# Two transformer layers on one chip: Gelu behind the last exponential, small products on GpSimd, second-half stacks on ScalarE, and the attentions' openings in a new order

### What is the reference?

```python
sh_msa, sc_msa, g_msa, sh_mlp, sc_mlp, g_mlp = split(silu(c) @ W_ada + b_ada, 6)
h = layernorm(x) * (1 + sc_msa) + sh_msa      # layer 1: layernorm(x) * ln1_w + ln1_b inside
q, k, v = heads(h @ W_qkv + b_qkv)            # layer 1: wq, wk, wv, no bias
o = softmax(q @ k.T / sqrt(18)) @ v
x = x + g_msa * (o @ W_proj + b_proj)
h = layernorm(x) * (1 + sc_mlp) + sh_mlp      # layer 1: ln2_w, ln2_b inside
x = x + g_mlp * (gelu(h @ W_fc1 + b_fc1) @ W_fc2 + b_fc2)
```

### What was edited?

The change has these parts. (1) The Gelu of the first two chunks of the first half's hidden tile (fc1 units 0 to 2) follows directly behind the last exponential; units 3 and 4 take their Gelu on the way out of PSUM; unit 3 and the first hidden split come ahead of the last group's transposes, whose copy goes to VectorE; the fc2 blocks are in a new order, the first one ahead of the projection. (2) A dummy exponential stands before the next layer's first modulation. (3) Six small products of layer 1's modulation move from VectorE to GpSimd. (4) Two more stacks of the second half are copied by ScalarE in place of VectorE. (5) At the openings, a second q/k unit comes ahead of the second half's transposes, the second half's q/k and v steps are placed anew, and the first group's maxima are handed on one step earlier.

```diff
@@ -66,7 +66,7 @@
 ADA_PARTS = (((0, 1), (2, 3, 4, 5)), ((0, 1), (2, 3), (4, 5)))
 
 
-SEL_BY_ACT = ((1, 0, 1, 0, 1, 1, 0, 1), (1, 0, 1, 0, 1, 1, 0, 1))
+SEL_BY_ACT = ((1, 0, 1, 0, 1, 1, 0, 1), (1, 0, 1, 1, 1, 1, 1, 1))
 
 
 def pair_heads(unit, tile, lp):
@@ -124,7 +124,7 @@
 
 def heads_steps(layer):
 
-    steps = [("qk", layer, 0, 2), ("tr", 0, layer, 1), ("qk_out", layer, 0, 2), ("qk", layer, 0, 0), ("mod", 0, layer, 1)]
+    steps = [("qk", layer, 0, 2), ("qk", layer, 0, 0), ("tr", 0, layer, 1), ("qk_out", layer, 0, 2), ("mod", 0, layer, 1)]
     steps += sel_steps(layer, 0, 2) + [("qk_out", layer, 0, 0), ("split", 0, layer, 1), ("qk", layer, 0, 1)]
     steps += sel_steps(layer, 0, 0) + [("qk_out", layer, 0, 1), ("v", layer, 0), ("v_out", layer, 0)]
     steps += [("qk", layer, 1, 2)] + sel_steps(layer, 0, 1) + [("qk_out", layer, 1, 2), ("v", layer, 1), ("v_out", layer, 1)]
@@ -133,9 +133,9 @@
 
 def first_half_rest(layer):
 
-    at = [(-10, ("qk", layer, 1, 1)), (-9, ("qk_out", layer, 1, 1)), (-7, ("sel", layer, 1, 4)),
-          (-4, ("v", layer, 2)), (-3, ("v_out", layer, 2)), (-2, ("v", layer, 3)), (-1, ("v_out", layer, 3)),
-          (1, ("qk", layer, 1, 0)), (2, ("qk_out", layer, 1, 0))]
+    at = [(-8, ("qk", layer, 1, 1)), (-5, ("v", layer, 2)), (-4, ("v_out", layer, 2)), (-4, ("qk_out", layer, 1, 1)),
+          (-3, ("v", layer, 3)), (-2, ("v_out", layer, 3)), (1, ("sel", layer, 1, 4)),
+          (3, ("qk", layer, 1, 0)), (4, ("qk_out", layer, 1, 0))]
     return at + [(PER_GROUP * g + PER_GROUP + 1, ("sel", layer, 1, e)) for g, e in enumerate((5, 6, 7, 3))]
 
 
@@ -147,6 +147,9 @@
           (13, ("tr", 1, layer, 0)), (14, ("mod", 1, layer, 0)), (16, ("split", 1, layer, 0))]
     for u in range(EARLY_FC1):
         at += [(18 + 2 * u, ("fc1", layer, 0, u)), (19 + 2 * u, ("fc1_out", layer, 0, u))]
+    end = NS - EARLY_AT
+    at += [(end, ("gelu", layer, c)) for c in range(2)]
+    at += [(end + 3, ("fc1", layer, 0, 3)), (end + 3, ("fc1_out", layer, 0, 3)), (end + 4, ("hsplit", layer, 0, 0))]
     return [(EARLY_AT + t, step) for t, step in at]
 
 
@@ -155,13 +158,11 @@
     def fc2(tt, *chunks):
         return [("fc2", layer, tt, c) for c in chunks]
 
-    steps = []
-    for u in range(EARLY_FC1, PAIRS):
-        steps += [("fc1", layer, 0, u), ("fc1_out", layer, 0, u)]
-    steps += [("tro", layer, 1), ("tro_hi", layer, 1), ("tro_lo", layer, 1), ("gelu", layer, 0)]
-    steps += [("proj", layer, 2), ("hsplit", layer, 0, 0), ("proj", layer, 3), ("hsplit", layer, 0, 1), ("x1", layer, 2),
-              ("stats", 1, layer, 2), ("x1", layer, 3), ("stats", 1, layer, 3), ("aggr", 1, layer, 1), ("hsplit", layer, 0, 2)]
-    steps += fc2(0, 0, 1, 2) + [("ln", 1, layer, 1)] + fc2(1, 0) + [("tr", 1, layer, 1)] + fc2(1, 1, 2)
+    steps = [("fc1", layer, 0, 4), ("fc1_out", layer, 0, 4)]
+    steps += [("tro", layer, 1), ("hsplit", layer, 0, 1), ("tro_hi", layer, 1), ("tro_lo", layer, 1)]
+    steps += fc2(0, 0) + [("proj", layer, 2), ("hsplit", layer, 0, 2), ("proj", layer, 3), ("x1", layer, 2)]
+    steps += [("stats", 1, layer, 2), ("x1", layer, 3), ("stats", 1, layer, 3), ("aggr", 1, layer, 1)]
+    steps += fc2(1, 0) + fc2(0, 1) + fc2(1, 1) + [("ln", 1, layer, 1), ("tr", 1, layer, 1)] + fc2(0, 2) + fc2(1, 2)
     steps += [("mod", 1, layer, 1), ("split", 1, layer, 1)]
     more = layer < LAYERS - 1
     steps.append(("x2", layer, 0))
@@ -177,7 +178,7 @@
         if u in (1, 2, 4):
             steps.append(("hsplit", layer, 1, u // 2))
     if more:
-        steps.append(("mod", 0, layer + 1, 0))
+        steps += [("exp_set",), ("mod", 0, layer + 1, 0)]
     steps += fc2(2, 0, 1, 2) + [("x2", layer, 2)]
     if more:
         steps += [("split", 0, layer + 1, 0), ("stats", 0, layer + 1, 2)]
@@ -197,7 +198,10 @@
         s = t + AHEAD
         if s < NS:
             at[t].append(("s1", layer, s))
-            if s % PER_GROUP == PER_GROUP - 1:
+
+            if s == PER_GROUP:
+                at[t] += [(kind, layer, 0) for kind in ("mx", "mx_hi", "mx_lo", "mx_out")]
+            elif s > PER_GROUP and s % PER_GROUP == PER_GROUP - 1:
                 for off, kind in zip((2, 2, 3, 3), ("mx", "mx_hi", "mx_lo", "mx_out")):
                     at[t + off].append((kind, layer, s // PER_GROUP))
     for n in range(BLOCKS):
@@ -230,7 +234,7 @@
     [(-14, ("ada_row", 0, 1)), (-13, ("ada_t", 0, 1)), (-12, ("ada_gate", 0, 2)), (-11, ("ada_gate", 0, 5)),
      (-11, ("b2_gate", 0)), (-10, ("ada_load", 1, 0)), (12, ("ada_row", 1, 0)), (13, ("ada_t", 1, 0)), (13, ("ada_load", 1, 1)),
      (20, ("ada_row", 1, 1)), (21, ("ada_gate", 1, 2)), (22, ("ada_t", 1, 1)), (21, ("ada_load", 1, 2)), (28, ("ada_row", 1, 2)),
-     (29, ("ada_gate", 1, 5)), (30, ("ada_t", 1, 2)), (31, ("b2_gate", 1))],
+     (29, ("ada_gate", 1, 5)), (30, ("ada_t", 1, 2)), (14, ("ada_ln", 0)), (31, ("ada_ln", 1)), (31, ("b2_gate", 1))],
     [])
 
 STEPS = schedule()
@@ -342,7 +346,7 @@
         ada_rows = hf[:, :, :].rearrange("p k n -> p (k n)")[:, 0:CREP]
         mod_a = sb("mod_a", (P, LAYERS, 2, 3))
         mod_b = sb("mod_b", (P, LAYERS, 2, 3))
-        mod_t = sb("mod_t", (P, 3))
+        mod_t = sb("mod_t", (P, 2, 3))
         ln_wb = sb("ln_wb", (P, 4, 3))
         gate = sb("gate", (P, LAYERS, 2, C))
         gate_b2 = sb("gate_b2", (P, LAYERS, C))
@@ -781,6 +785,10 @@
                 if kind == "ada_c":
                     act.wait_ge(cond_in, 32)
                     fn(csil[:, 1, :], csil[:, 0, :], ACT.Exp, scale=-1.0).then_inc(cond_exp, 1)
+                elif kind == "exp_set":
+
+                    act.wait_ge(cond_step, 3)
+                    fn(csil[:, 1, :], csil[:, 0, :], ACT.Exp, scale=-1.0)
                 elif kind == "ada_row":
                     layer, part = args
                     n = 32 * len(ADA_PARTS[layer][part])
@@ -878,7 +886,7 @@
                         else:
                             taken_out(act, "ada_row", 0, 1)
                     fn(probs[:, n % 2, t % GROUP, :], ps[:, :], ACT.Exp, scale=SCALE).then_inc(free, 1)
-                elif kind == "o_out":
+                elif kind == "o_out" and args[1] != 2 * GROUPS - 1:
                     layer, g = args
                     G = 2 * GROUPS * layer + g
                     ps, free = bank_filled(act, "pv", layer, g)
@@ -904,14 +912,13 @@
                             taken_out(act, "ada_row", 1, 2)
                     ps, free = bank_filled(act, "fc1", layer, h, u)
                     size = HALF * (min(2 * u + 2, FT) - 2 * u)
-                    fn(uf[:, TOK * u:TOK * u + size], ps[:, 0:size], gelu[layer] if h else ACT.Copy).then_inc(free, 1)
-                elif kind == "gelu" and args[1] == 0:
-                    layer, h = args
-                    for u in range(PAIRS):
-                        taken_out(act, "fc1", layer, h, u)
-                    for c in range(3):
-                        part = uf[:, 3 * HALF * c:3 * HALF * (c + 1)]
-                        fn(part, part, gelu[layer]).then_inc(gelu_done, 1)
+                    fn(uf[:, TOK * u:TOK * u + size], ps[:, 0:size], gelu[layer] if h or u >= EARLY_FC1 else ACT.Copy).then_inc(free, 1)
+                elif kind == "gelu":
+                    layer, c = args
+                    for u in range(3 * c // 2, (3 * c + 2) // 2 + 1):
+                        taken_out(act, "fc1", layer, 0, u)
+                    part = uf[:, 3 * HALF * c:3 * HALF * (c + 1)]
+                    fn(part, part, gelu[layer]).then_inc(gelu_done, 1)
 
         @block.vector
         def _(dve):
@@ -969,17 +976,6 @@
                         last = v.tensor_scalar(dst[0:3 * TAIL, layer, norm_of, 2:3], ps[0:3 * TAIL, 2 * P + 32 * j:2 * P + 32 * j + 1],
                                                float(which), None, ALU.add)
                     last.then_inc(free, 1)
-                    if layer == 1 and part != 1:
-
-                        norm_of = part // 2
-                        taken_out(dve, "ada_t", layer, part)
-                        dve.wait_ge(ln_in, 16 * 16)
-                        a, b = mod_a[:, layer, norm_of, :], mod_b[:, layer, norm_of, :]
-                        wait(dve, ada_step, 3 * norm_of)
-                        v.tensor_tensor(mod_t[:, :], a, ln_wb[:, 2 * norm_of + 1, :], ALU.mult).then_inc(ada_step, 1)
-                        dve.wait_ge(ada_step, 3 * norm_of + 1)
-                        v.tensor_tensor(b, b, mod_t[:, :], ALU.add).then_inc(ada_step, 1)
-                        v.tensor_tensor(a, a, ln_wb[:, 2 * norm_of, :], ALU.mult).then_inc(ada_step, 1)
                 elif kind == "w_split" and args == (0, W_QKV_TAIL):
                     split_tail(dve, v, *args)
                 elif kind == "stats":
@@ -1061,6 +1057,11 @@
                     ps, free = bank_filled(dve, "mx", layer, g)
                     dve.wait_ge(mx_hi, G + 1)
```

(18 more changed lines are left out.)

### What does the profiler show before the change?

How to read it: one execution, slowest core, us unless ns; L and a number is a source line. 1 busy time by engine, 2 the same in 40 slices (tenths; PEclk the granted TensorE clock), 3 DMA queues, 4 the chain that set the end, 5 groups by cost and what they waited for, 6 DMA issues and landing times.

```text
span 321.7 us, 5584 instructions; the slowest of 8 cores (317.2 to 321.7 us)
## 1 busy us (share of the span) xinstructions
PE 267.2 (83%) x2003; PEld 205.7 (64%) x2003; DVE 192.0 (60%) x399; ACT 146.5 (46%) x287; POOL 106.5 (33%) x85
## 2 busy tenths in 40 slices
PE   0608989989799798796799977898999996978996
PEld 0208856865455575485789967685666664867896
DVE  6292654776855997401845646777888975118441
ACT  1212531366356565644314145257676756544130
POOL 5650006647872900200313000657991002003120
PEclk9999995799799999799899999999999999997999
DMA  6963002125542213000000000034200000000001
GB/s 141 282 135 87 3 1 82 28 91 124 144 138 49 55 39 88 3 2 1 0 2 0 2 0 1 2 93 109 97 3 2 3 4 1 2 0 0 19 20 39
DMA packets 11594, 15.20 MB, mean 47 GB/s; under 512 B 3168, under 2 KB 8772, under 8 KB 11568
## 3 DMA queue, kind: packets, MB, share of 16 engines
q1 hardware_dynamic: 11568, 14.85, 17.3%
HBM read 14.12 MB, written 0.59 MB: 46 GB/s over the span
## 4 chain that ended last, share of the span: by engine, by line
PE 51%; DVE 13%; issue 13%; POOL 11%; ACT 5%; DMA 4%; SPq 3%; POOLq 0%; DVEq 0%; ACTq 0%
PE ps L582 15%; PE ps L770 8%; PE ps L706 5%; PE ps L724 5%; PE ps L688 5%; POOL w_fc L1189 3%; DVE mx L1056 3%; PE ps L667 3%; PE ps L583 2%; POOL w_stage L1184 2%; PE ps L625 2%; DMA w_stage<-L_cond_b_qkv 2%; PE ps L668 2%; SPq L535 2%; DMA w_stage<-L_cond_fc_b 2%
## 5 line engine op out<-in xcount | busy, mean ns | idle before, releaser
L1056 DVE TENSOR_REDUCE mx<-ps 128x1 f32<-128x512 f32 x128 | 84.7, 685 | 31.7 <-PE ps L688 31.0
L880 ACT ACTIVATE probs<-ps 128x512 f32<-128x512 f32 x128 | 72.9, 590 | 46.4 <-PE ps L706 44.5
L706 PE MATMUL ps<-q_stack,k_stack 128*128 128x256 f32 x256 | 57.7, 311 | 3.8 <-ACT probs L880 3.2
L688 PE MATMUL ps<-k_stack,q_stack 128*128 128x512 f32 x128 | 53.9, 432 | 5.1 <-DVE mx L1056 3.7
L706 PEld LDWEIGHTS ps<-q_stack,k_stack 128*128 128x128 f32 x256 | 40.9, 192 | 19.4 <-ACT probs L880 9.1
L724 PE MATMUL ps<-probs,v_sb 128*32 128x256 f32 x512 | 36.0, 401 | 1.6 <-ACT probs L880 1.6
L770 PE MATMUL ps<-w_fc,hid 128*128 128x288 f32 x216 | 33.2, 313 | 2.2 <-DVE hid L1113 1.3
L770 PEld LDWEIGHTS ps<-w_fc,hid 128*128 128x128 f32 x216 | 31.4, 203 | 3.4 <-issue 1.4
L582 PE MATMUL ps<-hpost,w_fc 128*128 128x256 f32 x216 | 31.5, 287 | 1.6 <-DVE hpost L1024 1.6
L688 PEld LDWEIGHTS ps<-k_stack,q_stack 128*128 128x128 f32 x128 | 24.9, 196 | 10.9 <-DVE mx L1056 3.7
L582 PEld LDWEIGHTS ps<-hpost,w_fc 128*128 128x128 f32 x216 | 28.3, 191 | 3.7 <-DVE hpost L1024 2.1
(11 more groups left out here) (136 smaller groups left out, 424.8 us busy)
## 6 DMA issues: line engine op xcount, KB each, us to landing
w_stage<-L_cond_W_fc SPq DMA_DIRECT2D x4, 576.0 KB
w_stage<-L_cond_fc_w SPq DMA_DIRECT2D x4, 576.0 KB
uf<-L_cond_ada_w SPq DMA_DIRECT2D x3, 576.0 KB
probs<-L_cond_W_ada SPq DMA_DIRECT2D x2, 576.0 KB
q_stack<-hid SPq DMA_DIRECT2D x64, 2.0 KB
w_stage<-L_cond_W_qkv SPq DMA_DIRECT2D x2, 432.0 KB
residual<-x SPq DMA_DIRECT2D x2, 288.0 KB, 6.3
uf<-L_cond_W_ada SPq DMA_DIRECT2D x1, 576.0 KB
```

The costliest lines, as they stand in the source:

```text
L688: mm(ps[:, :], q_stack[:, i, p, q0:q0 + P], k_stack[:, p, :], start=True, stop=True).then_inc(done, 1)
L706: last = mm(ps[:, HALF * a:HALF * (a + 1)], k_stack[:, p, P * kt:P * (kt + 1)], q_stack[:, i, p, :], start=True, stop=True)
L880: fn(probs[:, n % 2, t % GROUP, :], ps[:, :], ACT.Exp, scale=SCALE).then_inc(free, 1)
L1056: v.tensor_reduce(mx[:, G % MX_RING, qt, 2 * pp + i:2 * pp + i + 1], ps[:, :], AX.X, ALU.max, negate=True).then_inc(free, 1)
```

### What were the times without the change?

| what | before |
|---|---|
| median of 3 runs | 321.92 us (321.84 to 324.41) |
| profiled execution: its own time | 323.57 us |
| profiled execution: span of the slowest core | 321.7 us (cores: 317.2 to 321.7 us) |
| PE busy / PEld busy | 267.2 us (83%) / 205.7 us |
| DVE busy | 192.0 us (60%) |
| ACT busy | 146.5 us (46%) |
| POOL busy | 106.5 us (33%) |
| chain that ended last | PE 51%, DVE 13%, issue 13%, POOL 11%, ACT 5% |

### What was predicted before the run?

TensorE, busy 83% of the span, was taken to set the pace in both layers. Terms of 5.3 + 3.0 + 1.5 + 0.7 = 10.5 us, cut to three quarters, 8 us, gave 314 us, range 308.5 to 319.5.

### Faster or slower?

The kernel now needs 4.0% less time.

The kernel after took 310.65 us (median of 4 runs, 309.98 to 310.81) beside 323.08 us for the kernel before on the same chip; the ratio is 0.960, with a 95% interval of 0.957 to 0.963. The profiled execution took 310.60 us.

A forecast was written before the change was run, and what follows sets the result against it.

The forecast's parts named there:

- The three-column products: Layer 0's attention: tiny products held VectorE 2.66 and 1.11 us, delaying score matmuls; on POOL they save 3.0 us.
- The ends of the attentions: End of each attention: earlier Gelu and an fc2 block ahead of the projection save 3.0 and 2.3 us, 5.3 together.
- The forecast's way to a slower kernel: Early fc1 unit and hidden split delay the projection, ScalarE's extra stacks hold up exponentials: 326 us; slower by over 1%, 0.04.
- The opening of layer 1: Ahead of layer 1's transposes: one more q/k unit fills TensorE's 2.05 us idle time, counted as 1.5 us saved.
- The exponential's table and the earlier maxima: Table loaded in slack instead of ahead of the first probabilities, and earlier row maxima: may give 0.7 us.
- The stacks on ScalarE: Stacks moved to ScalarE: counted as nothing.
- the discount: On the whole 10.5 us sum: in-order queues usually keep some waits under another name, so three quarters, 8 us, taken.

### Why was the prediction right?

The forecast was 314 us, faster by over 1%, within 308.5 to 319.5 us. It took 310.65 us beside 323.08 us, 12.4 us less where 8 us were forecast. The main cause is that TensorE stands still less, at three places. On core 3, whose clock was 1.00 (2.4 GHz) behind its first exponential in both kernels, that part became 10.6 us shorter, and 8.7 us of it is idle time of TensorE, which fell from 32.4 to 23.7 us. Each of the three was confirmed by taking its part of the change back. Lengths below are those of a stretch between two instructions that every kernel has, as the median of the eight cores where no core is named:

- **The three-column products.** Six small multiplications and additions of layer 1's modulation ran on VectorE during layer 0's attention. The forecast said that they hold VectorE, that the next score matmul waits for its reduction, and that moving them to GpSimd saves 3.0 us. With this part alone on the kernel before, the time fell by 5.3 us (323.42 to 318.11 us), and layer 0's attention, from its first to its last exponential, by 5.5 us (81.9 to 76.4 us); on core 3, at full clock, by 3.5 us. Put back alone into the kernel after, they cost 3.6 us (314.26 us). The mechanism was only half named. The forecast took the instructions as costly on VectorE. They cost 0.15 us each where GpSimd idles, and last as long as GpSimd's instruction where it does not: with the products left on VectorE but issued 13 steps later, in GpSimd's idle time, the stretch took 76.3 us, as with them on GpSimd (76.1 us).
- **The ends of the attentions.** The forecast counted 3.0 us in layer 0 and 2.3 us in layer 1, 5.3 us together, from Gelu behind the last exponential and an fc2 block in the gap ahead of the projection. With the old ends alone the kernel took 316.57 us, 5.9 us more; by stretches it was 2.3 us and 2.9 us, 5.2 us together. So the sum held, and the two layers were the wrong way round: the waits at fc2 in layer 1, which the forecast took as shorter, were 0.72 and 0.85 us on core 3, as long as in layer 0. The forecast's way to a slower kernel, that the fc1 unit and hidden split put ahead of the last group's norm would delay the projection, did not come true: TensorE waits 0.56 us for it in place of 1.76 us, and 0.87 us newly for the transposes ahead of it.
- **The opening of layer 1.** The forecast counted 1.5 us for a q/k unit in the 2.05 us ahead of the transposes. On cores at full clock the old openings cost 1.4 us. What was not foreseen is that on some cores the clock fell behind this idle time: with the old openings alone, three of eight cores took 55.3 us from the last exponential to layer 1's first score tile where the others took 53.8 us, another 1.5 us. In the kernel before, too, three cores took 57.6 to 57.7 us and four of the others 56.1 to 56.2 us; in the kernel after, all eight took 52.4 us.
- **The exponential's table and the earlier maxima** were forecast to give 0.7 us. They gave nothing that shows at the end: the first exponential of layer 1 came 0.6 us sooner behind the first score tile (11.5 us in place of 12.1 us), but from that score tile to the last exponential it takes 80.2 us at full clock, in the kernel before and in the kernel after alike. No run took the table load back alone.
- **The stacks on ScalarE** were counted as nothing, and nothing was found: with them back on VectorE 311.53 us, not to be told from 310.65 us.

The step that failed is the discount: "in-order queues usually keep some of such waits under another name, so I take three quarters". The sum of the terms was 10.5 us. On core 3 the change took off 3.9 us in layer 0's attention, 3.8 us between the attentions, 0.0 us in layer 1's and 2.9 us at the end: 10.6 us, the sum without any discount. That the two agree to 0.1 us is in part luck, since the products gave more than was counted (3.5 us on this core for 3.0 us) and the table and the maxima less (nothing for 0.7 us). Waits did come back under another name, but the terms had already left room for that. Of 3.34 us of idle time at the end of layer 0's attention (1.76, 0.72 and 0.86 us) 3.0 us were counted and 2.3 us came off; of the 2.05 us at the opening 1.5 us were counted and 1.4 us came off. The discount took the same loss off once more.

The slowest cores differ by more, 321.7 to 308.8 us or 12.9 us, and the difference to 10.6 us is mostly in layer 0's attention (83.3 to 77.2 us). In the kernel before, that slowest core was the one with the longest hold and the most clock falls. Its six products lasted 6.7 us in sum, on core 3 they lasted 5.2 us, which makes 1.5 us; on the three cores at full clock the stretch grew with this sum (5.2, 5.3 and 6.6 us; 79.9, 80.1 and 81.3 us). And its clock fell twice in the stretch, to which the remaining 1.9 us over core 3 are left. On the slowest core of the kernel after it fell once, for 1.2 us over core 3 (77.2 and 76.0 us). So the gain beyond the sum is partly luck, too: the forecast had no term for the clock.

### What carries over to other kernels?

- A tiny instruction on VectorE that reads two operands in SBUF can be as long as what GpSimd is doing: here 2.66 us for three columns, and 0.15 us with GpSimd idle. Lay the two engines' timelines side by side. If the two instructions end together, the overlap is the cost, and either cure will do: the other engine, or a time at which GpSimd is idle.
- Where TensorE paces a stretch, count the idle time in front of its matmuls and what can be put there from the other half of the work. Take off what will come back as another wait in each term, from what stands behind it; here about a third of each wait came back, and a further discount on the whole sum made the forecast too small.
- Compare stretches between cores of equal granted clock first; here that split the gain into 10.6 us of schedule and a rest made of clock falls and of longer holds on the slowest core.

### What did the hardware show that was not expected?

A granted clock of 1.00 is 2.4 GHz, and one of 0.50 is 1.2 GHz; a value between is a stretch with both. The idle time of 2.05 us ahead of layer 1's transposes was followed by a lower clock on three of eight cores and by none on the other five, in the same program at the same place, in the kernel before as with the old openings alone. In the kernel before, on its slowest core, the clock also falls in layer 0's attention right behind the stall at the products, and once more behind a wait of 0.90 us for the transposes of the second norm. Its windows there (stretch, its length, busy time of PE, PEld, DVE, ACT and POOL, granted clock, DMA share, GB/s):

```profile
78.00:82.00 4.00, 2.86 (x26) 1.55 (x24) 3.93 (x5) 2.28 (x4) 3.82 (x2) 1.00 0.62 165
82.00:86.00 4.00, 3.35 (x20) 2.09 (x24) 3.95 (x8) 0.60 (x1) 2.69 (x2) 0.68 0.73 193
...
130.00:134.00 4.00, 3.39 (x24) 1.80 (x24) 1.17 (x5) 1.65 (x5) 1.40 (x1) 0.66 0.02 6
```

Not every fall costs time: on two cores of the kernel before the clock fell at the end of layer 0's attention, where TensorE waits anyway, and they took 56.1 us between the attentions, as a core at 1.00 did.

The kernel after has a fall in layer 1's attention on six of eight cores. On core 0:

```profile
250.00:254.00 4.00, 2.42 (x24) 1.47 (x17) 3.13 (x12) 2.25 (x6) 0.96 (x2) 0.99 0.01 4
254.00:258.00 4.00, 4.00 (x28) 2.19 (x26) 0.39 (x2) 2.04 (x5) 1.13 (x1) 0.59 0.01 2
```

It starts at the transposes of the second norm, for which TensorE had waited 0.83 us. Those six cores took 81.1 to 81.3 us in layer 1's attention and the other two, which had the same wait, 80.2 us, so a fall costs about 1 us. Over all eight profiled executions it came on 21 of 40 cores with the new openings and on 1 of 24 with the old ones. That may be a small price of the new openings, which is inside the 1.8 us by which they were better; no run isolated what in them brings it.

The table load took 1.28 us, and the Gelu behind it began at 141.63, 1.31 us after the end of the copy ahead of it (139.73 + 0.59 = 140.32). The Trainium skill ("ScalarE: Activation LUTs", section "What ACT_TABLE_LOAD costs") gives 1.283 us for the load and about 1.38 us for a drain, 2.66 us for a switch. The load agrees; of the drain this trace shows nothing, and the measurement decides.
